# Reordering the turn of a sparse graph layer on four engines

## The chip, the core and the metric

The kernel runs on one core of one Trainium2 chip. The metric is the device time of one execution in microseconds (us), with the inputs in device memory at the start and the output written back at the end.

## What is computed

`x` is [4096, 128], `adj` a random [4096, 4096] matrix of zeros and ones with about two ones in a row. The first layer is a graph attention with four heads and self loops, the second a normalised graph convolution; each is followed by a residual sum and a layer norm without parameters.

```python
Wh = (x @ W.T).reshape(n, 4, 32)
e = leaky_relu(score_l[:, :, None] + score_r.T[None, :, :], 0.2)
alpha = softmax(where(adj + I > 0, e, -inf), axis=2)
x = layernorm(x + elu(einsum('nhm,mhd->nhd', alpha, Wh)))
A2 = adj + 2 * I;  dis = rsqrt(sum(A2, axis=1))
x = layernorm(x + relu((A2 * dis[:, None] * dis[None, :] @ x) @ W1.T + b))
```

## The kernel before, in words

The kernel reads all 64 MB of `adj` once, finds the ones in it, and then works on lists of edges. The 4096 rows are cut into 8 panels of 512 rows (`PANELS`), and each panel is loaded in 8 pieces of 1 MB (`LOADS`) into the 8 slots of a ring. A slot is loaded again for the next panel as soon as TensorE has read it; SyncE issues these loads in order, and at most three are under way at a time.

Names of the steps, with their engines:

- `pack(q, k)` (TensorE, 16 matmuls) turns load k of panel q into words of 16 bits in `ps_words`; `code()` ahead of k = 0 clears and marks them. ScalarE's `words(q)` copies them to `words_sb`.
- `find(q)` (VectorE, some 40 small operations) takes the largest words, peels up to three ones from each and makes the sorted keys of each row and its `degree`. In its middle TensorE's `firsts(q)` sums the degrees over the rows ahead (`ps_first`), and `find` goes on with `off_middle`.
- ScalarE's `distances(q)` and VectorE's `place(q)` make the matrix `spread`, with which TensorE's `hand_out(q)` hands out rows to edges. ScalarE copies the result to `edge_data`.
- `index(q)` (VectorE) makes `starts` and `all_idx`. GpSimd then issues nine indirect gathers (128 rows of 544 bytes each) and makes 4 of the 9 selection tiles (`choose`, L323); VectorE makes the other 5 in `selects(q)`. TensorE's `turn_starts(q)` transposes `starts`; ScalarE copies it to `starts_t`.
- `scores(q)` (VectorE) works on the gathered rows. It makes `best`, which TensorE transposes in `turn_best(q)`, and runs two scans; `turn_back(q)` brings the result back. `weigh(q)` makes the scores, which ScalarE exponentiates (`prob`), and multiplies the gathered rows by them.
- `add_up(q)` (TensorE, 30 float32 matmul instructions) sums the weighted rows to the nodes in `att_out`.
- `attend(q)` (VectorE) divides; ScalarE's `elu_exp(q)` exponentiates; `moment(q)` (VectorE) adds x, which TensorE has transposed in `turn_x(q)`, and makes the moments. `root_var(q)` on ScalarE makes the reciprocal deviation. `norm(q)` on ScalarE scales the panel twice: `scaled`, which it stores to device memory, and `hidden`. `count_words(q)` (L622) and `root_degree(q)` (L636, L638) are two more ScalarE steps on panel q.

An engine works through its queue in order and waits on semaphores for the others. All of it is written out as turns: in turn q each engine runs the first steps of panel q, the middle ones (`scores`, `weigh`, `add_up`) of panel q-1 and the last ones (`attend`, `moment`, scaling) of panel q-2, while TensorE packs panel q+1. `alternate` weaves Python generators: one step of each in turn, up to its `yield`; `in_turn` runs them one behind the other. `mark` and `settle` count a semaphore of the engine, so that an operation waits for the result of an earlier one.

In turn 8 there is no panel to find. VectorE checks the limits (`bad`, L1042 to L1050), and TensorE waits for this (`bad_ready`), then runs 14 matmuls without use (`keep_warm`) ahead of `turn_best(7)`. Behind turn 9 the second layer gathers the stored rows with 72 indirect DMAs and multiplies; the change doesn't touch it. A second path (`general_path`) for dense inputs isn't taken.

## Time and profile before

| | us |
|---|---|
| median of 3 executions (lowest to highest) | 414.09 (413.56 to 414.95) |
| the profiled execution's own time | 413.53 |
| its span, first to last instruction | 411.5 |
| words(1) to words(2) on ScalarE (turn 1) | 25.73 |
| words(6) to words(7) (turn 6) | 30.73 |
| words(7) to the second layer | 62.14 |
| the second layer | 111.7 |

Busy time of each engine in the span, from the head of the page:

| engine | busy us | share of the span |
|---|---|---|
| TensorE matmul | 223.3 | 54% |
| VectorE | 211.4 | 51% |
| ScalarE | 122.4 | 30% |
| GpSimd | 175.1 | 43% |

A turn is counted here from the start of ScalarE's first copy of the words of one panel to the start of the same copy for the next. In the rows below PE is TensorE, DVE VectorE, ACT ScalarE, POOL GpSimd; ACTq is ScalarE's queue; the number in brackets at the end of a row is the idle time of the engine just ahead of it and what ended it. L numbers are lines of the kernel before.

### The profile page before, as it was taken

The page shows a single profiled execution, that of the slowest core. Times are in us where ns is not written, and L with a number is a line of the kernel's source. Part 1 is how long each engine was busy: PE and PEld are TensorE (multiplying, and loading weights), DVE is VectorE, ACT ScalarE, POOL GpSimd, SP SyncE. Part 2 cuts the span into 40 slices and gives each one's busy share as a digit, 9 for nine tenths or more (in the row PEclk, how much of TensorE's full clock was granted, in tenths as well). Part 3 has the DMA queues.
Part 4 walks back from the last instruction along what each step waited for, and adds up shares of the span by engine and source line. Part 5 has one row for each costly group of instructions (what it writes and reads, how often), then busy time and mean ns, then how long its engine had stood idle before and what let it go on. Part 6 is the DMA issues. An engine that isn't in the chain of part 4 may idle for free.

```text
span 411.5 us, 6520 instructions
## 1 busy us (share of the span) xinstructions
PE 223.3 (54%) x2275; PEld 183.1 (44%) x2280; DVE 211.4 (51%) x1062; ACT 122.4 (30%) x301; POOL 175.1 (43%) x180
## 2 busy tenths in 40 slices
PE   5852453816716716716716714737056796887840
PEld 2741333715715715715715704625025574665630
DVE  0114727575575575575575586573740555463220
ACT  3321414015215215215215217130230233342122
POOL 0000073480480480380480480570067777777710
PEclk9985555575575575575575575559756979698895
DMA  6999999999984984984980110120012323233311
GB/s 237 429 421 423 425 417 419 423 413 408 419 328 174 417 314 165 402 340 178 416 311 2 47 41 26 29 59 0 1 51 51 78 60 95 56 80 77 78 45 29
DMA packets 21769, 86.26 MB, mean 210 GB/s; under 512 B 4066, under 2 KB 8675, under 8 KB 13539
## 3 DMA queue, kind: packets, MB, share of 16 engines
q1 hardware_dynamic: 9938, 69.44, 41.5%
q0 software_dynamic: 4608, 9.74, 8.9%
q10 hardware_dynamic: 7186, 6.62, 4.8%
q8 instruction: 19, 0.31, 0.3%
q14 instruction: 18, 0.15, 0.1%
HBM read 79.36 MB, written 6.42 MB: 208 GB/s over the span
## 4 chain that ended last, share of the span: by engine, by line
DVE 24%; PE 19%; POOL 17%; ACT 15%; DMA 14%; issue 8%; SPq 1%; ACTq 0%; POOLq 0%; DVEq 0%
POOL s_ring L366 17%; DMA s_ring<-adj_cols 13%; PE s_ps_att L476 11%; ACT s_distance L631 4%; DVE s_top L797 3%; ACT s_scaled L658 3%; PE s_ps_x L462 3%; PE s_ps_words L392 2%; ACT s_hidden L665 2%; ACT s_sign L622 2%; DVE s_att_exp L1008 1%; ACT s_att_exp L643 1%; DVE s_att L998 1%; DVE s_att L1013 1%; DVE s_stats L1017 1%
## 5 line engine op out<-in xcount | busy, mean ns | idle before, releaser
L353 POOL DMA_INDIRECT s_gathered<-table_rows,s_all_idx x72 | 75.3, 1046 | 170.9 <-DVE s_all_idx L905 135.9
L366 POOL DMA_INDIRECT s_ring<-scaled_rows,s_all_idx x72 | 70.6, 981 | 46.1 <-DMA scaled_rows<-s_scaled 24.5
L462 PE MATMUL s_ps_x<-s_cst,s_x_t 128*128 128x128 f32 x64 | 16.6, 441 | 65.2 <-DVE s_moments L1022 65.2
L476 PE MATMUL s_ps_att<-s_gathered,s_select 128*128 128x136 f32 x240 | 44.5, 366 | 2.8 <-DVE s_gathered L966 2.8
L476 PEld LDWEIGHTS s_ps_att<-s_gathered,s_select 128*128 128x128 f32 x240 | 43.1, 272 | 3.7 <-issue 3.7
L392 PE MATMUL s_ps_words<-s_pack_w,s_ring 128*128 128x8 bf16 x1024 | 34.4, 168 | 18.4 <-DMA s_ring<-adj_cols 18.4
L462 PEld LDWEIGHTS s_ps_x<-s_cst,s_x_t 128*128 128x128 f32 x64 | 14.3, 328 | 65.9 <-DVE s_moments L1022 65.9
L574 PE MATMUL s_ps_att<-s_ring 128*128 128x256 f32 (+1 forms) x144 | 34.1, 389 | 17.3 <-DMA s_ring<-scaled_rows,s_all_idx 17.1
L392 PEld LDWEIGHTS s_ps_words<-s_pack_w,s_ring 128*128 128x128 bf16 x1024 | 31.1, 102 | 26.4 <-DMA s_ring<-adj_cols 21.1
L797 DVE MAX8 s_top<-s_words_sb 128x8 f32<-128x128 f32 x64 | 13.6, 280 | 50.7 <-ACT s_words_sb L616 50.7
L574 PEld LDWEIGHTS s_ps_att<-s_ring 128*128 128x128 f32 x144 | 26.7, 213 | 26.8 <-DMA s_ring<-scaled_rows,s_all_idx 23.6
L1077 DVE SCALAR_TENSOR_TENSOR s_att<-s_ps_seg,s_dis,s_bias_sb 128x128 f32<-128x128 f32 x32 | 9.0, 344 | 55.0 <-PE s_ps_seg L553 55.0
L631 ACT ACTIVATE s_distance<-s_cst,s_off_middle 128x512 f16<-128x512 f32 (+1 forms) x32 | 19.6, 683 | 33.2 <-DVE s_off_middle L846 33.2
L323 POOL TENSOR_SCALAR s_select<-s_cst,s_edge_data 128x256 f32<-128x256 f32 (+1 forms) x32 | 29.0, 917 | 0.3
L616 ACT ACTIVATE s_words_sb<-s_ps_words 128x512 f32<-128x512 f32 x16 | 8.7, 594 | 60.7 <-PE s_ps_words L392 60.7
L484 PE MATMUL s_ps_words<-s_row_data,s_ones_w 128*128 128x512 bf16 x77 | 22.0, 437 | 1.2 <-issue 1.2
L420 PE MATMUL s_ps_edge<-s_row_data,s_spread 128*128 128x26 bf16 x120 | 10.6, 183 | 18.9 <-DVE s_spread L875 18.9
L564 PE MATMUL s_ps_att<-s_two_ident,s_scaled 128*128 128x128 f32 x64 | 12.7, 365 | 12.5 <-ACT s_scaled L705 12.5
L323 DVE TENSOR_SCALAR s_ring<-s_cst,s_all_row 128x256 f32<-128x256 f32 (+1 forms) x72 | 19.2, 349 | 0.0
L420 PEld LDWEIGHTS s_ps_edge<-s_row_data,s_spread 128*128 128x128 bf16 x120 | 9.8, 104 | 19.5 <-DVE s_spread L875 19.5
L564 PEld LDWEIGHTS s_ps_att<-s_two_ident,s_scaled 128*128 128x128 f32 x64 | 11.9, 278 | 12.7 <-ACT s_scaled L705 12.7
L643 ACT ACTIVATE s_att_exp<-s_att 128x512 f32<-128x512 f32 x8 | 5.0, 630 | 41.7 <-DVE s_att L998 41.7
(169 smaller groups left out, 464.2 us busy)
## 6 DMA issues: line engine op xcount, KB each, us to landing
s_ring<-adj_cols SPq DMA_DIRECT2D x64, 1024.0 KB, 8.4
table_rows<-s_table ACTq DMA_DIRECT2D x4, 544.0 KB, 17.1
s_x_t<-x_cols SPq DMA_DIRECT2D x4, 512.0 KB, 7.8
scaled_rows<-s_scaled ACTq DMA_DIRECT2D x8, 256.0 KB, 4.9
out<-s_result ACTq DMA_DIRECT2D x8, 256.0 KB, 2.4
s_gathered<-table_rows,s_all_idx POOLq DMA_INDIRECT x72
s_ring<-scaled_rows,s_all_idx POOLq DMA_INDIRECT x72, 2.6
s_cst<-consts SPq DMA_DIRECT2D x1, 212.5 KB, 2.9
```

Source lines behind the costliest of these rows:

```text
L323: eng.tensor_scalar(out_cols[:, 0:hi - lo], cst[:, C_ROWS + lo:C_ROWS + hi], row, None, ALU.is_equal)\
L353: pool.indirect_dma_start(out=gathered[:, half, c, :], out_offset=None, in_=table_rows, in_offset=bass.IndirectOffsetOnAxis(ap=all_idx[:, ...
L366: pool.indirect_dma_start(out=rows2[:, q, c, :], out_offset=None, in_=scaled_rows, in_offset=bass.IndirectOffsetOnAxis(ap=all_idx[:, q, c: ...
L392: ins = nc.tensor.matmul(ps_words[:, j, w:w + BWORDS], lhsT=values[:, b, j * P:(j + 1) * P, 1], rhs=pack_w[:], start=False, stop=True, ski ...
L420: nc.tensor.matmul(edge_out[:, c, :], lhsT=rows, rhs=row_data[:, t, 0:TAKEN], start=(j == TILES_OF[c][0]), stop=True, skip_group_check=True)
L462: ins = nc.tensor.matmul(ps_x[:, j * D:(j + 1) * D], lhsT=x_t[:, t * P:(t + 1) * P], rhs=cst[:, C_IDENT:C_IDENT + P], start=True, stop=True)
L476: ins = nc.tensor.matmul(att_out[:, j // 2, j % 2, :], lhsT=select_cols(half, c, j), rhs=gathered[:, half, c, :], start=(c == WINDOW[j][0] ...
L484: nc.tensor.matmul(ps_words[:, 0:2, :].rearrange("p j w -> p (j w)"), lhsT=ones_w[:], rhs=row_data[:].rearrange("p t s -> p (t s)")[:, 0:B ...
L564: nc.tensor.matmul(out_cols[:, j * P:(j + 1) * P], lhsT=scaled[:, half, j, :], rhs=two_ident[:], start=(j == 0), stop=True, skip_group_che ...
L574: ins = nc.tensor.matmul(out_cols[:, cols], lhsT=rows2[:, q, c, :], rhs=select2[:, q % SELECTS, c, 0:len(TILES_OF[c]) * P], start=False, s ...
L631: nc.scalar.activation(distance[:, j, 0:(hi - lo) * P], cst[:, C_EDGES + lo * P:C_EDGES + hi * P], ACT.Abs, bias=off_middle[:, j:j + 1]).t ...
L797: nc.vector.max(top[:, 0, j, 8 * s:8 * s + 8], words_sb[:, j, s * WORDS // 2:(s + 1) * WORDS // 2]).then_inc(words_read, 1)
```

## The change

The steps themselves stay; their order on TensorE, VectorE and ScalarE is another.

- VectorE: `find(q)` runs alone, then `place(q)`, then `attend(q-2)`, then `index(q)` alone, and then `moment(q-2)` woven with `scores(q-1)` and `weigh(q-1)`. In `find` one `yield` goes, in `scores` four are added.
- TensorE: `firsts(q)` stands behind `pack(q+1, 0)`; `hand_out(q)` behind `pack(q+1, 1)`; `turn_x(q-2)` behind `hand_out(q)` in place of `turn_x(q-1)` at the head of the turn; `turn_starts(q)` ahead of `turn_best` and `turn_back`; packs 4 to 7 behind these; and `add_up(q-1)` behind the last pack.
- ScalarE: the copy to `edge_data` stands right behind `distances(q)`; `norm` is split into `scale_out` and `hide`, with the copy to `starts_t` between them; `count_words(q)` and `root_degree(q)` close the turn.

```diff
--- before.py
+++ after.py
@@ -514,36 +514,34 @@
             pe.wait_ge(proj_saved, BLOCKS // PAIR)
             pe.wait_ge(bias_saved, 1)
 
-            for q in range(PANELS + 1):
-                if q >= 1:
-                    turn_x(q - 1)
-                pack(q + 1, 0) if q < PANELS else None
+            for q in range(PANELS + 2):
                 if q < PANELS:
+                    pack(q + 1, 0)
                     firsts(q)
-                    for k in (1, 2):
+                    pack(q + 1, 1)
+                    hand_out(q)
+                if q >= 2:
+                    turn_x(q - 2)
+                if q < PANELS:
+                    for k in (2, 3):
                         pack(q + 1, k)
-                    hand_out(q)
-                    pack(q + 1, 3)
+                    turn_starts(q)
                 if q == PANELS:
                     pe.wait_ge(bad_ready, 1)
                     nc.tensor.matmul(ps_first[0:1, 0:1], lhsT=bad_row[:], rhs=cst[:, C_ROWS:C_ROWS + 1], start=True,
                                      stop=True).then_inc(bad_summed, 1)
                     pe.wait_ge(words_copied, 2 * PANELS)
                     keep_warm(14)
-                if q >= 1:
+                if 1 <= q <= PANELS:
                     turn_best(q - 1)
                     turn_back(q - 1)
                 if q < PANELS:
-                    pack(q + 1, 4)
-                    turn_starts(q)
-                    pack(q + 1, 5)
+                    for k in (4, 5, 6, 7):
+                        pack(q + 1, k)
                 if q == PANELS:
                     keep_warm(4)
-                if q >= 1:
+                if 1 <= q <= PANELS:
                     add_up(q - 1)
-                if q < PANELS:
-                    for k in (6, 7):
-                        pack(q + 1, k)
 
             def lin(q):
 
@@ -649,7 +647,7 @@
                 act.wait_ge(act_stat, q + 1)
                 nc.scalar.activation(rstd[:], log_var[:], ACT.Exp, scale=-0.5).then_inc(rstd_done, 1)
 
-            def norm(q):
+            def scale_out(q):
 
                 half = q % 2
                 wait(act, scaled_stored[half], 16 * (q // 2))
@@ -661,36 +659,40 @@
                 act.wait_ge(scaled_ready, TILES * q + TILES)
                 act.dma_start(scaled_rows.rearrange("(q p j) d -> p q (j d)", q=PANELS, p=P)[:, q, :],
                               scaled[:, half, :, :].rearrange("p j d -> p (j d)")).then_inc(scaled_stored[half], 16)
+
+            def hide(q):
+
                 for j in range(TILES):
-                    nc.scalar.activation(hidden[:, TILES * q + j, :], att[:, half, j, :], ACT.Identity,
+                    nc.scalar.activation(hidden[:, TILES * q + j, :], att[:, q % 2, j, :], ACT.Identity,
                                          scale=rstd[:, j:j + 1], bias=off_mean[:, j:j + 1]).then_inc(hidden_ready, 1)
 
             for q in range(PANELS + 2):
                 if q < PANELS:
                     words(q)
+                    distances(q)
+
+                    act.wait_ge(edges_spread, q + 1)
+
+                    wait(act, weighted, CHUNKS // BATCH * (q - 1))
+                    wait(act, share_ready, SHARE * (q - 1))
+                    nc.scalar.activation(edge_data[:, q % 2, :, :], edge_out, ACT.Copy).then_inc(edges_saved, 1)
                 if q >= 2:
                     elu_exp(q - 2)
                     root_var(q - 2)
-                if q < PANELS:
-                    distances(q)
-                    count_words(q)
-                    root_degree(q)
-                if q >= 2:
-                    norm(q - 2)
-                if q < PANELS:
-
-                    act.wait_ge(edges_spread, q + 1)
-
-                    wait(act, weighted, CHUNKS // BATCH * (q - 1))
-                    wait(act, share_ready, SHARE * (q - 1))
-                    nc.scalar.activation(edge_data[:, q % 2, :, :], edge_out, ACT.Copy).then_inc(edges_saved, 1)
                 if 1 <= q <= PANELS:
                     act.wait_ge(score_ready, q)
                     nc.scalar.activation(prob[:], score[:], ACT.Exp).then_inc(score_exp, 1)
+                if q >= 2:
+                    scale_out(q - 2)
                 if q < PANELS:
                     act.wait_ge(starts_turned, q + 1)
                     wait(act, scanned, q)
                     nc.scalar.activation(starts_t[:], starts_out, ACT.Copy).then_inc(starts_saved, 1)
+                if q >= 2:
+                    hide(q - 2)
+                if q < PANELS:
+                    count_words(q)
+                    root_degree(q)
 
             for half in range(2):
                 act.wait_ge(scaled_stored[half], 16 * PANELS // 2)
@@ -840,7 +842,6 @@
                 gated()
                 mark(*(nc.vector.match_replace(rest_keys[:, j, :], keys[:, j, 0:8], every[j], 0.0)
                        for j in range(TILES)))
-                yield
                 dve.wait_ge(first_done, q + 1)
                 a = ps_first[:, 0:TILES]
                 nc.vector.scalar_tensor_tensor(out=off_middle[:], in0=a, scalar=-2.0, in1=degree[:, of(q)],
@@ -927,17 +928,21 @@
                 mark(nc.vector.tensor_tensor(score[:, 0, :, :], data[:, :, LEFT:LEFT + HEADS], r, ALU.add),
                      nc.vector.tensor_tensor(score[:, 1, :, :], data[:, :, LEFT:LEFT + HEADS],
                                              data[:, :, LEFT + HEADS:TAKEN], ALU.add))
+                yield
                 settle()
                 mark(nc.vector.scalar_tensor_tensor(out=score[:], in0=score[:], scalar=SLOPE, in1=score[:],
                                                     op0=ALU.mult, op1=ALU.max))
+                yield
                 dve.wait_ge(starts_saved, q + 1)
                 dve.wait_ge(best_turned, q + 1)
                 mark(nc.vector.tensor_tensor_scan(so_far[:, 0:LONG - 1], starts_t[:, 0:LONG - 1],
                                                   seg_out[:, 0:LONG - 1], -FAR, ALU.add, ALU.max))
+                yield
                 settle()
                 nc.vector.tensor_tensor_scan(greatest[:, LONG - 2:HALO - 1:-1], starts_t[:, LONG - 1:HALO:-1],
                                              so_far[:, LONG - 2:HALO - 1:-1], -FAR, ALU.add, ALU.max)\
                     .then_inc(scanned, 1)
+                yield
 
             def weigh(q):
 
@@ -1032,8 +1037,13 @@
                     .then_inc(mean_ready, 1)
 
             for q in range(PANELS + 2):
-                alternate(*([find(q)] if q < PANELS else []),
-                          *([in_turn(attend(q - 2), moment(q - 2))] if q >= 2 else []))
+                if q < PANELS:
+                    alternate(find(q))
+                    place(q)
+                if q >= 2:
+                    alternate(attend(q - 2))
+                if q < PANELS:
+                    alternate(index(q))
                 if q == PANELS:
                     mark, settle = running(dve, vec_flag)
                     cut = [bad[:, k * BLOCKS:(k + 1) * BLOCKS] for k in range(3)]
@@ -1048,12 +1058,8 @@
                     mark(nc.vector.tensor_tensor(missed, found[:], signs[:], ALU.not_equal))
                     settle()
                     nc.vector.tensor_reduce(bad_row[:], bad[:], AX_X, ALU.add).then_inc(bad_ready, 1)
-                if q < PANELS:
-                    place(q)
-                if 1 <= q <= PANELS:
-                    scores(q - 1)
-                alternate(*([index(q)] if q < PANELS else []),
-                          *([weigh(q - 1)] if 1 <= q <= PANELS else []))
+                alternate(*([moment(q - 2)] if q >= 2 else []),
+                          *([in_turn(scores(q - 1), weigh(q - 1))] if 1 <= q <= PANELS else []))
                 if q < PANELS:
                     selects(q)
             dve.wait_ge(bad_summed, 1)
```

## Rows read from the trace of the kernel before

**Rows 1.** Busy time by stretch: turns 1 and 6, turns 7 and 8 with what follows them

```profile
57.97:83.70 25.73, 16.51 (x231) 14.58 (x231) 16.36 (x86) 5.99 (x13) 12.03 (x12) 0.54 1.01 419
...
206.93:237.66 30.73, 16.03 (x231) 14.27 (x231) 19.60 (x105) 10.19 (x24) 13.08 (x14) 0.61 0.30 107
237.66:299.80 62.14, 24.41 (x166) 19.46 (x167) 39.98 (x180) 19.29 (x47) 21.00 (x22) 0.67 0.11 29
```

**Rows 2.** Chain that ended last, in order of time: start us, us, what

```profile
216.71 2.08 PE s_ps_x L462 x8
...
260.45 6.37 PE s_ps_att L476 x30
```

**Rows 3.** VectorE in order of time, turns 0 and 1; idle time before in brackets

```profile
36.36 1.64 DVE L797 MAX8 s_top<-s_words_sb 128x8 f32<-128x128 f32 x8 [11.14 <-ACT s_words_sb L616]
...
43.07 0.15 DVE L846 SCALAR_TENSOR_TENSOR s_off_middle<-s_ps_first,s_degree 128x4 f32<-128x4 f32 x1
...
47.99 0.18 DVE L885 TENSOR_TENSOR s_edge_pos<-s_cst,s_edge_data 128x9 f32<-128x9 f32 x1 [1.85 <-ACT s_edge_data L686]
...
49.63 0.16 DVE L910 COPY s_all_row<-s_edge_data 128x9 f32<-128x9 f32 x1
...
58.71 1.65 DVE L797 MAX8 s_top<-s_words_sb 128x8 f32<-128x128 f32 x8 [7.62 <-ACT s_words_sb L616]
...
66.78 0.15 DVE L846 SCALAR_TENSOR_TENSOR s_off_middle<-s_ps_first,s_degree 128x4 f32<-128x4 f32 x1
...
68.75 1.11 DVE L875 TENSOR_SCALAR s_spread<-s_distance,s_degree 128x384 bf16<-128x384 f16 x4
```

**Rows 4.** GpSimd in order of time, turn 1

```profile
61.77 3.62 POOL L323 TENSOR_SCALAR s_select<-s_cst,s_edge_data 128x128 f32<-128x128 f32 x4
```

**Rows 5.** VectorE in order of time, turn 8 and behind it

```profile
266.84 0.17 DVE L984 TENSOR_TENSOR s_quotient<-s_ps_att,s_alone 128x16 f32<-128x16 f32 x1 [4.43 <-PE s_ps_att L476]
...
270.15 0.69 DVE L1008 SCALAR_TENSOR_TENSOR s_att_exp<-s_att_exp,s_ps_x 128x512 f32<-128x512 f32 x1 [0.76 <-ACT s_att_exp L643]
...
272.61 0.38 DVE L1022 BATCH_NORM_AGGREGATE s_moments<-s_stats 128x2 f32<-128x6 f32 x4
...
275.70 0.27 DVE L1050 TENSOR_REDUCE s_bad_row<-s_bad 128x1 f32<-128x112 f32 x1
...
281.56 0.48 DVE L935 TENSOR_TENSOR_SCAN s_so_far<-s_starts_t,s_ps_seg 36x159 f32<-36x159 f32 x1 [5.01 <-PE s_ps_seg L438]
282.06 0.45 DVE L938 TENSOR_TENSOR_SCAN s_greatest<-s_starts_t,s_so_far 36x143 f32<-36x143 f32 x1
...
283.47 0.23 DVE L954 TENSOR_TENSOR s_score<-s_score,s_shift 128x72 f32<-128x72 f32 x1
...
288.75 0.17 DVE L984 TENSOR_TENSOR s_quotient<-s_ps_att,s_alone 128x16 f32<-128x16 f32 x1 [2.96 <-PE s_ps_att L476]
```

**Rows 6.** ScalarE in order of time, turn 6

```profile
222.97 1.13 ACT L622 ACTIVATE s_sign<-s_words_sb,s_eps 128x1024 bf16<-128x1024 f32 x1
...
224.52 1.63 ACT L658 ACTIVATE s_scaled<-s_att,s_off_mean_dis,s_rstd_dis 128x128 f32<-128x128 f32 x4
...
226.56 1.65 ACT L665 ACTIVATE s_hidden<-s_att,s_off_mean,s_rstd 128x128 f32<-128x128 f32 x4 [0.41 <-ACT s_scaled L658]
...
229.79 0.26 ACT L689 ACTIVATE s_prob<-s_score 128x72 f32<-128x72 f32 x1 [1.33 <-DVE s_score L954]
```

**Rows 7.** TensorE in order of time, turn 1

```profile
66.38 0.59 PE L392 MATMUL s_ps_words<-s_pack_w,s_ring 128*128 128x8 bf16 x16 [0.66 <-DMA s_ring<-adj_cols]
...
71.63 0.30 PE L434 MATMUL s_ps_seg<-s_cst,s_best 128*36 128x16 f32 x2
...
72.19 0.29 PE L438 MATMUL s_ps_seg<-s_cst,s_best 128*36 128x16 f32 x2
```

**Rows 8.** TensorE in order of time, turn 8

```profile
285.00 3.71 PE L476 MATMUL s_ps_att<-s_gathered,s_select 128*128 128x136 f32 x30 [1.06 <-DVE s_gathered L966]
```

**Rows 9.** ScalarE's queue in order of time, behind turn 8

```profile
297.70 0.33 ACTq L662 DMA_DIRECT2D scaled_rows<-s_scaled  x1
```

More of the change, by code:

```diff
@@ L670, in _ @@
                     words(q)
-                if q >= 2:
-                    elu_exp(q - 2)
-                    root_var(q - 2)
-                if q < PANELS:
                     distances(q)
-                    count_words(q)
-                    root_degree(q)
-                if q >= 2:
-                    norm(q - 2)
-                if q < PANELS:
                     act.wait_ge(edges_spread, q + 1)
@@ L686, in _ @@
                     nc.scalar.activation(edge_data[:, q % 2, :, :], edge_out, ACT.Copy).then_inc(edges_saved, 1)
+                if q >= 2:
+                    elu_exp(q - 2)
+                    root_var(q - 2)
                 if 1 <= q <= PANELS:
@@ L1034, in _ @@
             for q in range(PANELS + 2):
-                alternate(*([find(q)] if q < PANELS else []),
-                          *([in_turn(attend(q - 2), moment(q - 2))] if q >= 2 else []))
+                if q < PANELS:
+                    alternate(find(q))
+                    place(q)
+                if q >= 2:
+                    alternate(attend(q - 2))
+                if q < PANELS:
+                    alternate(index(q))
                 if q == PANELS:
```

## The prediction

> **What bounds the kernel now.** I read the cut into stretches first. Turn 1 takes 25.73 us at 419 GB/s [rows 1]. From the end of it (83.70) to 237.66 there are five turns in 153.96, that is 30.79 each; in the last no engine is busy for more than 19.60 of its 30.73 [rows 1]. The 8 MB of loads and 0.63 MB of gathers of a turn would take 21.5 at 419 GB/s. So nothing is full there: a loop of waits sets the turn. The chain that ended last shows the loop. The words of a panel are copied when its last pack is done; that pack stands behind `add_up`, about 6 (6.37 in turn 7); `firsts` stands behind `turn_x`, 2.08, which waits until `moment`, woven into `find`, has ended [rows 2]. `find` alone, up to `off_middle`, takes 6.71 (36.36 to 43.07) with GpSimd idle, and 8.07 (58.71 to 66.78) in turn 1, where GpSimd makes its selection tiles from 61.77 on for 3.62 [rows 3, 4]. In a full turn it is woven with `attend` and `moment`. And between `distances` and the copy to `edge_data` ScalarE runs L622, the roots and both scalings: from 222.97 to 228.2 [rows 6]. Turns 7 and 8 and the end of panel 7 take 60.04, from 237.66 to the last store at 297.70 [rows 1, 9]; the second layer behind it isn't touched.
>
> **The new turn, step by step**, from the start of the words' copy on ScalarE.
> - Copy to the first MAX8: 0.74 (57.97 to 58.71) [rows 1, 3].
> - `find` to `off_middle`: bounds 6.71 and 8.07 [rows 3]. GpSimd now makes its tiles from about 1.4 to 5.1 of this turn: `all_idx` at 15.7 (below), 12.2 for the gathers (index end of turn 0 at 49.6 to 61.77) [rows 3, 4] and a little for a slow first one, less a turn. In turn 1 the same 3.62 cost 1.36. Here some 2.7 of it meets the small operations behind the MAX8: I take 1.1, so 7.8. `firsts` waits no longer than before: `add_up` ends near 1.9, the marks and pack 0 near 3.5, and the degrees come at about 6.
> - `off_middle` to the end of `place`: 3.08 (66.78 to 69.86) [rows 3].
> - `attend`: 2.55 (266.84 to 269.39, where the 0.76 idle ahead of 270.15 begins) [rows 5]. It covers `hand_out` and the copy to `edge_data`, which took 1.85 of VectorE's idle time in turn 0 [rows 3]. That idle time is the cost of `hand_out` if the cover goes.
> - `index`: 1.8 (47.99 to 49.79) [rows 3]. It ends at 16.0 with the starts.
> - `moment` woven with `scores`: `moment` alone runs 2.84 from its first operation to the end of its aggregates (270.15 to 272.99) [rows 5]. The four small operations of `scores` and the second scan (0.45) come on top, the first scan fits in its gaps: 3.7 to the end of the scans. TensorE has by then done `hand_out` (end near 13.1), `turn_x` 2.1 [rows 2], packs 2 and 3 (0.6 each at most), and `turn_starts` and `turn_best` (the same three transposes; 71.63 to 72.48 for one) [rows 7], so `best_turned` comes at about 18.1 and the first scan starts at about 18.5: no wait, by 0.4.
> - End of the scans to the scores: 1.2 (282.51 to 283.70) [rows 5], but in turn 8, where TensorE is faster: its `add_up` takes 3.71 there and 6.37 in turn 7 [rows 2, 8]. I add 0.2: 1.4. The scores stand at 21.2.
> - What is late next is ScalarE. Behind the scores it runs `prob` 0.3; `scale_out` with its store 2.0 (224.52 to 226.56); `starts_t` 0.3 (a copy like `prob`); `hide` 1.6; L622 and the two roots 1.6 (222.97 to 224.52) [rows 6]: 5.8, and then the words' copy. The packs are done at 20.0 (scans) + 0.7 + 4 x 0.5 = 22.7, and VectorE at 24.5. So words that are packed at 22.7 wait for ScalarE until 27.0.
>
> The sum: 0.74 + 7.8 + 3.08 + 2.55 + 1.84 + 3.7 + 1.4 + 5.8 = 26.9, with a semaphore's 0.1: 27.0 against 30.79. `add_up` costs nothing: it runs from 22.5 to at most 28.9, beside ScalarE's end and the next `find`; if that cover went, it would be up to 6.4 per turn. Nor does the `yield` that goes: it hands over to nothing. All DMAs keep their queues: SyncE's 64 loads, GpSimd's 9 gathers a panel (the 5 selections of VectorE are behind `weigh` as before), ScalarE's store. The store now stands behind `prob` and ahead of `starts_t`, and its issue is in the 2.0.
>
> **Turn 1** has no panel q-2. VectorE: `place` ends at 69.86, the edges come 1.85 later, `index` 1.84 to 73.5, `scores` with `turn_best` 2.4 to 75.9, scores at 77.3, and ScalarE is free for words at 79.5. But the loads end later. Pack 2 waited for its load until 66.38 [rows 7], and 8 MB of loads with 0.63 MB of gathers at 419 GB/s are 2.7 a load [rows 1]: five more end at 79.9, packed at 80.4. Words(2) start at 80.4, not 83.70: 3.3 gained. The next panel's last load lands by the same rate at 101.3; pack 7 wants it at 103. It fits, barely; from there the loads get ahead (22 us of transfers in 27).
>
> **Turns 2 to 6**: 5 x (30.79 - 27.0) = 19.0 gained.
>
> **Turns 7 and 8.** Scores(6) stand at 21.2 behind words(7), `add_up(6)` starts 1.3 later (283.70 to 285.00) [rows 5, 8] and takes 6.37 [rows 2]: 28.8. `attend(6)` 2.6: 31.4. The check of limits 1.7: 33.1. It no longer has `moment(6)` ahead of it. From its end to the first scan 5.6 (275.97 to 281.56), `keep_warm(14)` within it; from there to the scores 2.1 [rows 5], and 0.2 for the woven steps of `moment(6)`: 41.0. `add_up(7)` 1.3 and 3.71 [rows 8]: 46.1. From `attend(7)` to the store 8.95 (288.75 to 297.70) [rows 5, 9]; `turn_x(7)` now stands behind `add_up(7)` and takes up to 2.1, within the 3.3 to its reader. Together 55.0 against 60.04: 5.0 gained. The gathered rows of panel 7 are there by 30.5.
>
> In all 3.3 + 19.0 + 5.0 = 27.3. The profiled execution had 411.5 in its span and 413.53 as its time: 384.2 and 386.2. The median of the runs was 0.56 above that execution: **387** (386.8).
>
> **A rule against the change.** The rows show what GpSimd's tiles do to `find`: 8.07 instead of 6.71 [rows 3, 4]. The Trainium skill (SBUF — State Buffer, "SBUF: two separate sides") calls the port pair of VectorE and GpSimd an exclusive lock, held for a whole instruction, under which the loser fully blocks. The trace agrees that they disturb each other, but VectorE lost 1.36 of 3.62, not all of it. The result that full blocking would give is the second rival.
>
> **The rivals.**
> 1. **Loads hold the turn.** Packs 4 to 7 come in one bunch at the end, and packs 2 and 3 late, so six loads are asked for within 7 us, and the gathers run at the same time. `turn_starts` and `turn_best` stand behind pack 3 in TensorE's queue, so a late load stops VectorE's scan. For it: turn 1 ran at 419 GB/s, and panel 3 fits by 2 us only. Against it: a later turn has 27 us for 21.5 of transfers. At 1.5 us a turn: 387 + 7.5 = 394.5. Chance 0.10.
> 2. **GpSimd's tiles stop `find` in full.** All 3.6 are lost instead of 1.1, six times over: 387 + 15 = 402. Against it: turn 1 [rows 3, 4]. Chance 0.07.
> 3. **`find` is hardly disturbed** (6.7) and the weaving is as tight as the operations: 26.0 a turn, 387 - 6.5 = 380.5. Chance 0.10.
> 4. **Slower.** A ring of waits: load into slot 3, pack 3, `turn_best`, scans, packs 4 to 7, next loads. It decides once a turn is longer than 30.79 + (3.3 + 5.0)/5 = 32.4, that is if slot 3's load landed over 32 us behind its issue at about 16. At 33 a turn the time is 417. Against it: loads that TensorE waited for in turn 1 came 0.66 late [rows 7]. Chance 0.03.
> 5. **It does nothing**, as ScalarE's work behind the scores gives all back. It needs 5.4 more there than the rows have, in every turn: 414. Chance 0.02.
>
> The forecast itself has 0.68, with 382 to 392 as its own range: `find` from 6.71 to 8.07 is -1.1 to +0.3 a turn, times six, and each of the eight other terms may be off by a tenth or two. The range of 379 to 396 holds the forecast, rivals 1 and 3, and leaves out the others. Faster by over 0.3% (1.2 us, about what a measurement of this kernel can tell from no change) 0.95, within it 0.02, slower 0.03.
>
> **What would show it right or wrong.** Turns 2 to 6 near 27.0. The copy of the words ends a wait for nothing of TensorE: L622 and the roots run up to it, and the last pack has been done for some 4 us. `find` runs 7 to 8 us without `attend` inside. No load is waited for after turn 2. `turn_best` is done before the first scan wants it. In turn 8 the check of limits ends near 33 behind words(7). It would be wrong most of all if TensorE's queue (pack 3 or slow transposes) came late to `turn_best`, or if GpSimd's tiles cost more at their new place.

## The result

| | us |
|---|---|
| before, median of 4 executions | 414.06 (413.56 to 414.95) |
| changed, median of 4 executions | 386.3 (383.17 to 390.69) |
| ratio | 0.930, 95% interval 0.921 to 0.939 |
| forecast | 387 (379 to 396) |
| profiled execution of the changed kernel, span and time | 381.1, 383.17 |

The ratio is that of the mean times and leaves out the execution of 390.69, which counts as slow because it took over 1.5% longer than the fastest one. A second job ran the changed kernel unedited on another chip: 382.38, ratio 0.923 (0.918 to 0.928). The changed kernel's executions spread more (383 to 391 in the first job) than those of the kernel before. The shares of the gain below come from the profiled execution of the first job. From here on an L number is a line of the kernel whose trace is shown.

Busy time by stretch of the changed kernel; the stretches are turn 1, turn 6, and turns 7 and 8 with what follows them, up to the second layer, as in [rows 1]. The columns are the stretch, its length, the busy time of TensorE's matmuls, its weight loads, VectorE, ScalarE and GpSimd, then TensorE's granted clock, the busy share of the DMA engines, and GB/s:

```profile
59.69:80.98 21.29, 8.87 (x194) 7.22 (x195) 16.01 (x81) 5.79 (x13) 9.28 (x10) 0.50 1.01 403
...
187.32:213.99 26.67, 16.17 (x233) 14.89 (x233) 21.78 (x105) 10.09 (x25) 12.26 (x14) 0.56 0.45 156
213.99:270.25 56.26, 25.38 (x187) 21.42 (x187) 41.51 (x184) 19.87 (x51) 17.05 (x19) 0.71 0.10 28
```

Turn 1 takes 21.29 instead of 25.73, turn 6 takes 26.67 instead of 30.73, and VectorE's busy time in it rose from 19.60 to 21.78. Part of that is what GpSimd's tiles hold up: without them (e3 below) it is 21.34, although VectorE then makes four selections more, which take 0.95.

ScalarE at the end of turn 6, which answers to [rows 6]:

```profile
206.68 0.30 ACT L646 ACTIVATE s_log_var<-s_moments,s_eps 128x4 f32<-128x4 f32 x1 [4.31 <-DVE s_moments L1027]
...
208.43 0.26 ACT L684 ACTIVATE s_prob<-s_score 128x72 f32<-128x72 f32 x1 [1.22 <-DVE s_score L959]
208.60 1.64 ACT L656 ACTIVATE s_scaled<-s_att,s_off_mean_dis,s_rstd_dis 128x128 f32<-128x128 f32 x4
...
210.69 0.30 ACT L690 ACTIVATE s_starts_t<-s_ps_first 36x160 f32<-36x160 f32 x1 [0.46 <-ACT s_scaled L656]
210.90 1.63 ACT L666 ACTIVATE s_hidden<-s_att,s_off_mean,s_rstd 128x128 f32<-128x128 f32 x4
212.44 1.13 ACT L620 ACTIVATE s_sign<-s_words_sb,s_eps 128x1024 bf16<-128x1024 f32 x1
...
213.99 1.07 ACT L614 ACTIVATE s_words_sb<-s_ps_words 128x512 f32<-128x512 f32 x2
```

From the exponent of the scores (208.43) on there is one queue: `prob`, `scale_out`, `starts_t`, `hide`, L620 (the count) and, in 0.4, the roots (not shown); then at 213.99 the words of panel 7, with no idle time ahead of them. TensorE's last four packs for them ended at 209.5:

```profile
207.60 1.87 PE L392 MATMUL s_ps_words<-s_pack_w,s_ring 128*128 128x8 bf16 x64
```

So words that are packed wait 4.5 for ScalarE, as forecast.

VectorE in the same turn, which answers to [rows 3]:

```profile
188.05 1.64 DVE L799 MAX8 s_top<-s_words_sb 128x8 f32<-128x128 f32 x8 [2.99 <-ACT s_words_sb L614]
189.72 0.84 DVE L805 TENSOR_SCALAR s_power<-s_top 128x64 int32<-128x64 int32 x1
...
190.55 0.91 DVE L811 CAST s_whole<-s_top 128x64 int32<-128x64 f32 x1
191.50 0.23 DVE L817 TENSOR_TENSOR s_top<-s_top,s_power 128x64 f32<-128x64 f32 x1
191.64 0.19 DVE L820 TENSOR_SCALAR s_high<-s_whole 128x64 int32<-128x64 int32 x1
191.74 0.38 DVE L821 TENSOR_SCALAR s_low<-s_whole 128x64 int32<-128x64 int32 x1
...
196.18 0.15 DVE L847 SCALAR_TENSOR_TENSOR s_off_middle<-s_ps_first,s_degree 128x4 f32<-128x4 f32 x1
...
199.17 0.17 DVE L989 TENSOR_TENSOR s_quotient<-s_ps_att,s_alone 128x16 f32<-128x16 f32 x1
...
201.62 0.18 DVE L886 TENSOR_TENSOR s_edge_pos<-s_cst,s_edge_data 128x9 f32<-128x9 f32 x1
...
203.25 0.16 DVE L911 COPY s_all_row<-s_edge_data 128x9 f32<-128x9 f32 x1
...
206.56 0.42 DVE L942 TENSOR_TENSOR_SCAN s_greatest<-s_starts_t,s_so_far 36x143 f32<-36x143 f32 x1
...
208.16 0.23 DVE L959 TENSOR_TENSOR s_score<-s_score,s_shift 128x72 f32<-128x72 f32 x1
...
210.41 1.33 DVE L323 TENSOR_SCALAR s_select<-s_cst,s_edge_data 128x256 f32<-128x256 f32 x5
```

`find` runs from 188.05 to 196.18, 8.13. `place` ends at 199.26, `attend` begins at 199.17, while the last operation of `place` is still running, `index` at 201.62, and its last operation starts at 203.25; the scans end at 206.98, the scores at 208.39. The selections end at 211.74, and VectorE idles until the words come.

### The profile page after: what moved, and what is told of

Read it like the earlier page. It is cut to its first block, busy times and chain, and to the rows that moved or that the text cites. A ratio compares the mean times of both kernels' runs of the same rounds, so it can differ in the third digit from the quotient of the medians.

```text
span 381.1 us, 6521 instructions
## 1 busy us (share of the span) xinstructions
PE 216.3 (57%) x2275; PEld 179.9 (47%) x2280; DVE 223.1 (59%) x1062; ACT 121.6 (32%) x301; POOL 168.7 (44%) x180
## 4 chain that ended last, share of the span: by engine, by line
DVE 37%; POOL 18%; DMA 16%; issue 10%; ACT 9%; PE 6%; SPq 1%; ACTq 0%; POOLq 0%; DVEq 0%
POOL s_ring L366 18%; DMA s_ring<-adj_cols 14%; DVE s_top L799 3%; PE s_ps_att L476 3%; ACT s_scaled L656 3%; DVE s_power L805 2%; DVE s_spread L876 2%; ACT s_hidden L666 2%; DVE s_att L1003 2%; ACT s_sign L620 1%; DVE s_rest_keys L843 1%; DVE s_top L817 1%; DVE s_att L995 1%; DVE s_stats L1022 1%; DVE s_att_exp L1013 1%
## 5 line engine op out<-in xcount | busy, mean ns | idle before, releaser
L353 POOL DMA_INDIRECT s_gathered<-table_rows,s_all_idx x72 | 70.7, 983 | 147.4 <-DVE s_all_idx L906 115.6
L476 PE MATMUL s_ps_att<-s_gathered,s_select 128*128 128x136 f32 x240 | 46.4, 378 | 4.0 <-DVE s_gathered L971 4.0
L476 PEld LDWEIGHTS s_ps_att<-s_gathered,s_select 128*128 128x128 f32 x240 | 45.1, 282 | 4.8 <-issue 4.8
L572 PE MATMUL s_ps_att<-s_ring 128*128 128x256 f32 (+1 forms) x144 | 31.9, 373 | 20.1 <-DMA s_ring<-scaled_rows,s_all_idx 20.1
L392 PE MATMUL s_ps_words<-s_pack_w,s_ring 128*128 128x8 bf16 x1024 | 33.0, 168 | 16.4 <-DMA s_ring<-adj_cols 16.3
L572 PEld LDWEIGHTS s_ps_att<-s_ring 128*128 128x128 f32 x144 | 25.3, 203 | 29.0 <-DMA s_ring<-scaled_rows,s_all_idx 26.2
L323 POOL TENSOR_SCALAR s_select<-s_cst,s_edge_data 128x256 f32<-128x256 f32 (+1 forms) x32 | 27.2, 864 | 0.3
L401 PE MATMUL s_ps_first<-s_degree_w,s_before_w 128*128 128x4 bf16 x8 | 1.5, 184 | 29.9 <-DVE s_degree_w L832 29.9
L728 ACT ACTIVATE s_agg_cols<-s_ps_att 128x512 f32<-128x512 f32 x8 | 4.8, 597 | 38.1 <-PE s_ps_att L572 38.1
L401 PEld LDWEIGHTS s_ps_first<-s_degree_w,s_before_w 128*128 128x128 bf16 x8 | 0.8, 103 | 30.6 <-DVE s_degree_w L832 30.6
```

Source lines behind the costliest of these rows:

```text
L323: eng.tensor_scalar(out_cols[:, 0:hi - lo], cst[:, C_ROWS + lo:C_ROWS + hi], row, None, ALU.is_equal)\
L353: pool.indirect_dma_start(out=gathered[:, half, c, :], out_offset=None, in_=table_rows, in_offset=bass.IndirectOffsetOnAxis(ap=all_idx[:, ...
L392: ins = nc.tensor.matmul(ps_words[:, j, w:w + BWORDS], lhsT=values[:, b, j * P:(j + 1) * P, 1], rhs=pack_w[:], start=False, stop=True, ski ...
L476: ins = nc.tensor.matmul(att_out[:, j // 2, j % 2, :], lhsT=select_cols(half, c, j), rhs=gathered[:, half, c, :], start=(c == WINDOW[j][0] ...
L572: ins = nc.tensor.matmul(out_cols[:, cols], lhsT=rows2[:, q, c, :], rhs=select2[:, q % SELECTS, c, 0:len(TILES_OF[c]) * P], start=False, s ...
```

## Where the time went

| stretch | before | changed | gained | forecast |
|---|---|---|---|---|
| start to words(1) | 57.97 | 59.69 | -1.7 | 0 |
| turn 1 | 25.73 | 21.29 | 4.4 | 3.3 |
| turns 2 to 6 | 153.96 | 133.01 | 20.95 | 19.0 |
| words(7) to the last store of the layer | 60.04 | 53.45 | 6.6 | 5.0 |
| from there to the end | 113.80 | 113.66 | 0.1 | 0 |
| span | 411.5 | 381.1 | 30.4 | 27.3 |

The first two rows belong together. In the profiled execution words(1) start 1.7 later, for their last pack waited for its load until 59.07; words(2) start at 80.98 against the forecast of 80.4. The 1.7 is not the change's doing: in the other profiles below, of the changed kernel and of its variants, words(1) start between 57.9 and 59.1 (59.7 in e2) and words(2) between 79.5 and 81.5, but for e2.

Turns 7 and 8: VectorE, which answers to [rows 5], and the last store, which answers to [rows 9]:

```profile
243.50 0.17 DVE L989 TENSOR_TENSOR s_quotient<-s_ps_att,s_alone 128x16 f32<-128x16 f32 x1 [4.72 <-PE s_ps_att L476]
...
246.94 0.27 DVE L1060 TENSOR_REDUCE s_bad_row<-s_bad 128x1 f32<-128x112 f32 x1
...
251.15 0.48 DVE L938 TENSOR_TENSOR_SCAN s_so_far<-s_starts_t,s_ps_seg 36x159 f32<-36x159 f32 x1 [1.50 <-PE s_ps_seg L438]
...
258.48 0.17 DVE L989 TENSOR_TENSOR s_quotient<-s_ps_att,s_alone 128x16 f32<-128x16 f32 x1 [2.96 <-PE s_ps_att L476]
```

```profile
267.44 0.33 ACTq L660 DMA_DIRECT2D scaled_rows<-s_scaled  x1
```

Behind words(7) at 213.99 `attend(6)` starts 29.5 later (forecast 28.8), the check of limits is done at 33.2 (33.1), the first scan comes at 37.2 (38.7), `attend(7)` at 44.5 (46.1), the store at 53.45 (55.0). The 1.5 that the forecast has too much lies between the check and the scan. TensorE there, which answers to [rows 8]:

```profile
243.30 1.05 PE L462 MATMUL s_ps_x<-s_cst,s_x_t 128*128 128x128 f32 x8
...
247.62 2.97 PE L484 MATMUL s_ps_words<-s_row_data,s_ones_w 128*128 128x512 bf16 x13 [0.16 <-issue]
```

The transposes of x take 1.05 here, not 2.08 [rows 2], and the run of matmuls without use 2.97, not 4.44. The same two before:

```profile
273.05 2.08 PE L462 MATMUL s_ps_x<-s_cst,s_x_t 128*128 128x128 f32 x8 [6.24 <-DVE s_moments L1022]
...
276.55 4.44 PE L484 MATMUL s_ps_words<-s_row_data,s_ones_w 128*128 128x512 bf16 x13 [0.33 <-issue]
```

Two stretches of each kernel show the clock; the columns are busy time of the engines, then the granted TensorE clock, first changed, then before:

```profile
243.30:245.40 2.10, 1.05 (x10) 0.86 (x8) 1.80 (x6) 0.00 (x0) 2.10 (x3) 1.00 0.12 21
246.80:250.80 4.00, 3.37 (x19) 1.66 (x21) 2.82 (x12) 0.12 (x1) 0.00 (x0) 1.00 0.00 0
```

```profile
273.00:275.20 2.20, 2.08 (x8) 1.78 (x8) 1.57 (x8) 1.25 (x4) 2.20 (x4) 0.50 0.19 32
276.50:281.00 4.50, 4.45 (x15) 1.63 (x15) 0.05 (x1) 1.65 (x4) 0.00 (x0) 0.67 0.16 58
```

In the changed kernel `turn_x(6)` follows `add_up(6)` without a gap, at the upper level of the clock (1.00, 2.4 GHz). Before, TensorE had been idle for 6 us ahead of it and was at the lower level (0.50, 1.2 GHz), and it rose only within the run of matmuls: it was 0.50 up to 279.5 and 1.00 behind that.

## The experiments

Each ran beside the kernel before; the turn is turn 6 (words(6) to words(7)), `find` is the time from its first MAX8 to `off_middle` in a turn of that profile. The first four ran on one chip, the next four on a second, the last four on a third.

| kernel | median us | ratio to before (95%) | turn 6 | `find` |
|---|---|---|---|---|
| before | 414.1 | | 30.73 | woven |
| a0, changed, again | 382.38 | 0.923 (0.918 to 0.928) | 26.66 | 8.13 |
| e1, count early | 377.82 | 0.912 (0.908 to 0.916) | 25.70 | 8.74 |
| e6, short tail | 366.08 | 0.883 (0.879 to 0.887) | 23.33 | 7.86 |
| e7, short tail, no GpSimd tiles | 363.14 | 0.878 (0.874 to 0.882) | 23.15 | 6.69 |
| e2, add_up ahead of packs 6, 7 | 391.94 | 0.944 (0.940 to 0.948) | 27.31 | 6.71 |
| e3, no GpSimd tiles | 374.41 | 0.903 (0.900 to 0.906) | 25.26 | 6.70 |
| e4, attend in find | 395.37 | 0.950 (0.943 to 0.957) | 27.25 | 9.24 with attend |
| e5, moment in one piece | 390.81 | 0.944 (0.938 to 0.951) | 27.65 | 6.71 |
| e8, count early, no tiles | 367.08 | 0.886 (0.883 to 0.890) | 23.69 | 6.70 |
| e9, tiles ahead of gathers | 379.47 | 0.914 (0.909 to 0.920) | 25.84 | 6.71 |
| e10, short tail, tiles first | 365.73 | 0.879 (0.875 to 0.884) | 23.29 | 6.96 |
| b1, before with add_up last | 406.5 | 0.984 (0.979 to 0.990) | 28.71 | woven |

### The changed kernel again (a0)

> The changed kernel once more, unedited, for its spread and as the neighbour of the next three on the same chip. The turns from 2 to 6 were 26.7 us in its profile. If its executions differ by where the loads stand, this profile shows another time in turn 0 or 1 and the same 26.7 behind it; if they differ in every turn, the 26.7 moves. Time 383 to 391.

Every turn is the same as in the first profile to 0.02; words(1) to words(2) as well. The executions of this job lie between 381.1 and 384.8, and their median of 382.38 just below the 383 to 391 expected. What made two of the first job's executions 388.6 and 390.7 no profile shows; it stays open.

### Is it ScalarE's queue? (e1, e6)

```diff
--- e1: count early
                     words(q)
                     distances(q)
+                    count_words(q)
+                    root_degree(q)
                     act.wait_ge(edges_spread, q + 1)
...
                     hide(q - 2)
-                if q < PANELS:
-                    count_words(q)
-                    root_degree(q)
--- e6: short tail
                     words(q)
+                    count_words(q)
+                if q >= 3:
+                    hide(q - 3)
+                if q < PANELS:
                     distances(q)
+                    root_degree(q)
...
-                if q >= 2:
-                    hide(q - 2)
-                if q < PANELS:
-                    count_words(q)
-                    root_degree(q)
+            hide(PANELS - 1)
--- both, and in e7, e8 and e10: TensorE in turn 8, ahead of the matmul on bad_row
+                    pe.wait_ge(starts_saved, PANELS)
```

The added wait in turn 8 only keeps `ps_first`, which that matmul overwrites, until ScalarE has copied the starts from it.

> ScalarE's count of the words and the two roots (1.6 us) stand behind the distances instead of at the end of the turn, where ScalarE waits 1.9 us for the edges. Theory A (ScalarE's queue behind the scores sets the turn; packs and VectorE are ready some 2 to 4 us earlier): the turn falls from 26.7 to 25.1, in all 6 x 1.6 = 9.6 us less. Theory B (the turn is set by TensorE's last pack or by VectorE's own queue): no change.

> ScalarE's hide goes behind the words of the next turn too, beside the count; the roots go behind the distances. Behind the scores ScalarE has only prob, scale_out and the starts left (2.5 us). Theory A: the turn is then set by VectorE's selections (end at 24.4 behind the words, next MAX8 right behind): 23.7 a turn, 18 us less in all, near 368. The loads then need 22 of 23.7 us, so theory L (loads hold the next turn) would show waits for the ring and a turn of 24.5 or more. Theory B: no change from 26.7.

Both shorten the turn, so ScalarE's queue was what set it: by 1.0 in e1 and by 3.3 in e6, which is 0.883 of the time of before. In e6 VectorE has hardly any slack left: its selections end at 197.5, where the next MAX8 begins. In e1 0.6 of the expected 1.6 is missing. VectorE and GpSimd in its turn 6:

```profile
182.50 1.65 DVE L799 MAX8 s_top<-s_words_sb 128x8 f32<-128x128 f32 x8 [1.42 <-ACT s_words_sb L615]
...
191.24 0.15 DVE L847 SCALAR_TENSOR_TENSOR s_off_middle<-s_ps_first,s_degree 128x4 f32<-128x4 f32 x1
```

```profile
184.74 3.37 POOL L323 TENSOR_SCALAR s_select<-s_cst,s_edge_data 128x128 f32<-128x128 f32 x4
```

`find` takes 8.74, not 8.13: the tiles begin 2.24 behind the first MAX8 (in the changed kernel 0.67) when the MAX8 operations are over; in the changed kernel the first tile (188.72 to 189.35) falls on these and costs nothing.

### GpSimd's tiles (e3, e8, e9)

```diff
--- e3 (and in e8 on top of e1, in e7 on top of e6)
-SHARE = 4
+SHARE = 0
--- e9 (on the changed kernel) and in e10 on top of e6; GpSimd
-                pool.wait_ge(idx_ready, q + 1)
+                pool.wait_ge(edges_saved, q + 1)
                 wait(pool, att_summed, q - 1)
+                for c in range(SHARE):
+                    choose(nc.gpsimd, select[:, half, c, :], c, edge_data[:, half, c, ROW:ROW + 1], share_ready)
+                pool.wait_ge(idx_ready, q + 1)
...
-                for c in range(SHARE):
-                    choose(nc.gpsimd, select[:, half, c, :], c, edge_data[:, half, c, ROW:ROW + 1], share_ready)
```

> GpSimd makes no selection tiles, VectorE makes all nine behind weigh, where it has 2 us to spare. If the tiles disturb find as in turn 1 of the kernel before, find falls from 8.1 to 6.7 and the turn from 26.7 to 25.3: 8 us less in all. If they cost nothing there: no change.

> Count and roots behind the distances as in e1, and no tiles on GpSimd as in e3. In e1 the turn fell to 25.70 only, not 25.1, and find took 8.74 instead of 8.13. Theory G (the turn came nearer to GpSimd's tiles, which take back 0.6 of the 1.6): without the tiles find takes 6.70 and the turn is 25.26 - 1.6 = 23.7. Theory B (0.6 of ScalarE's 1.6 had never been on the path): 24.3.

> The changed kernel with GpSimd's four tiles ahead of its nine gathers, right behind the edges. Theory G: find is left alone (6.70 instead of 8.13) and the gathers, 1.8 us later, still land well before the next turn wants them; the tiles now run beside attend's end and index, which may lose some of it. 25.3 a turn if they lose nothing, 26.7 if they lose the same 1.4. 0 to 8 us less in all.

e3 and e8 came out as expected if the tiles disturb `find`, to 0.05: 25.26 and 23.69. So the tiles cost the changed kernel 1.4 a turn, and the 0.6 missing in e1 was theirs. e9 gained 0.8 of the 1.4. VectorE in its turn 5, `off_middle` and three operations of `index`, and the tiles:

```profile
165.59 0.15 DVE L848 SCALAR_TENSOR_TENSOR s_off_middle<-s_ps_first,s_degree 128x4 f32<-128x4 f32 x1
...
171.66 0.56 DVE L895 TENSOR_TENSOR s_edge_keys<-s_edge_data,s_edge_mask 128x144 f32<-128x144 f32 x1
172.14 0.40 DVE L896 TENSOR_SCALAR s_counts<-s_edge_pos 128x9 f32<-128x9 f32 x1
172.21 0.33 DVE L899 TENSOR_SCALAR s_starts<-s_edge_prod 128x36 f32<-128x36 f32 x1
```

```profile
170.57 3.73 POOL L323 TENSOR_SCALAR s_select<-s_cst,s_edge_data 128x128 f32<-128x128 f32 x4 [10.03 <-ACT s_edge_data L679]
```

`find` is down to 6.71, and `index` lost some 0.6 (its product at 171.66 takes 0.56, without tiles 0.31). The tiles take something wherever VectorE works on small operations.

### The short tail with and without tiles (e7, e10)

> As the short tail, and GpSimd makes no selection tiles: VectorE makes all nine, 1.0 us more behind weigh. If GpSimd's tiles cost find 1.4 us (8.1 instead of 6.7) the turn is 23.7 + 1.0 - 1.4 = 23.3, unless loads hold it; if they cost find nothing it is 24.7.

> The short tail of e6 with the tiles ahead of the gathers. e6 had 23.33 a turn with find at 7.86. If index and moment lose nothing: 23.33 - 1.16 = 22.2, where VectorE's own queue and the loads (22 us of transfers a turn) are both full; theory L (loads) then shows 22.5 or more with waits for the ring. Near 358 to 361.

e7 is the fastest version that ran: 363.14, a ratio of 0.878. Its turn of 23.15 is VectorE's own queue; the nine selections are followed by the next MAX8 with no idle time:

```profile
171.19 2.28 DVE L323 TENSOR_SCALAR s_select<-s_cst,s_edge_data 128x128 f32<-128x128 f32 x9
173.39 1.63 DVE L801 MAX8 s_top<-s_words_sb 128x8 f32<-128x128 f32 x8
```

e10 missed: 23.29, hardly less than e6, though `find` fell by 0.9. `index` and the products and selections behind it took the rest back, since here every us of VectorE counts. In its median, 365.73, it is likewise level with e6 and not near the expected 358 to 361. TensorE waited half a us for a load, too, ahead of the last pack for words(6):

```profile
170.56 0.59 PE L393 MATMUL s_ps_words<-s_pack_w,s_ring 128*128 128x8 bf16 x16 [0.55 <-DMA s_ring<-adj_cols]
```

That pack was done at 171.15, and ScalarE began words(6) at 171.86: the loads are not yet what holds this turn, but they are within 1 us of it.

### The change's own parts, undone one by one (e2, e4, e5)

```diff
--- e2, TensorE
-                    for k in (4, 5, 6, 7):
+                    for k in (4, 5):
                         pack(q + 1, k)
                 if q == PANELS:
                     keep_warm(4)
                 if 1 <= q <= PANELS:
                     add_up(q - 1)
+                if q < PANELS:
+                    for k in (6, 7):
+                        pack(q + 1, k)
--- e4, VectorE
+                alternate(*([find(q)] if q < PANELS else []),
+                          *([attend(q - 2)] if q >= 2 else []))
                 if q < PANELS:
-                    alternate(find(q))
                     place(q)
-                if q >= 2:
-                    alternate(attend(q - 2))
--- e5, VectorE
-                alternate(*([moment(q - 2)] if q >= 2 else []),
-                          *([in_turn(scores(q - 1), weigh(q - 1))] if 1 <= q <= PANELS else []))
+                alternate(*([moment(q - 2)] if q >= 2 else []))
+                alternate(*([in_turn(scores(q - 1), weigh(q - 1))] if 1 <= q <= PANELS else []))
```

> add_up goes back ahead of packs 6 and 7; all else as changed. It starts at 22.2 behind the words and takes 5.7, the two packs 1.0: the words wait until 28.9 instead of 26.7. Theory A (ScalarE's tail hides all but the last part of it): 2.3 a turn, 14 us more in all. The rival (add_up behind the last pack is worth its whole 5.7 a turn): 34 us more.

> attend is woven into find again instead of standing between place and index. Theory: find grows by some 2.0 to 2.5, attend's 2.55 leaves the place where it covers hand_out, and 1.85 idle for the edges comes back: 1.3 to 1.8 a turn, 8 to 11 us more in all. The rival (attend costs the same wherever it stands): no change.

> moment runs in one piece ahead of scores instead of woven with it. moment alone takes 3.7 with its wait for the reciprocal root, then scores waits about 1 for the transposed best: the scans end at about 6.1 behind index instead of 3.3, 2.8 a turn, 17 us more in all. The rival (VectorE has slack before the next words, so it is hidden): no change.

All three made turn 6 longer, each by less than expected: 0.65 instead of 2.3, 0.6 instead of 1.3 to 1.8, 1.0 instead of 2.8. In e2 and e5 the difference is one number: a longer turn puts the tiles under the first MAX8 operations or ahead of them, and `find` falls from 8.13 to 6.71. 0.65 + 1.42 is 2.1, not far from the 2.3 expected; 1.0 + 1.42 is 2.4, and in e5 the scans end 6.0 behind the end of `index` instead of 3.6, the same 2.4. In e4 the woven pair takes 9.24, 1.1 more than `find` alone, and the place that `attend` left, 2.45, is mostly filled by a wait of 1.85 for the edges: 4.92 instead of 5.44 from `off_middle` to `index`.

e4's turn 2 took 31.93. In it VectorE waited:

```profile
DVE s_quotient L989 <- PE s_ps_att L476: 4.8, 1, 4.8
```

`attend`, inside `find`, stands in the queue ahead of work on which the turn depends, and waits for `add_up`, which has just begun.

Turn 6 alone doesn't give the time. The medians of e2, e4 and e5 lie 9.6, 13.0 and 8.4 above the 382.38 of a0, where 14, 8 to 11 and 17 were expected, so in all e4 cost more than expected. Part of this lies outside the later turns:

- e2's turn 1 took 28.20, not 21.29. There is no panel q-2 yet, so ScalarE has no scaling to do and nothing hides `add_up`: it ran for 6.30 from 80.83 on, ahead of the last two packs. This is what its place behind the packs is worth where no other queue covers it.
- Turn 2 took 31.93 in e4 and 29.34 in e5, against 26.27 in the changed kernel.
- Behind words(7) TensorE's clock differed. In the changed kernel the run of matmuls without use took 2.97 and `add_up(7)` 3.71, both at a granted clock of 1.00. In e4 they took 4.88 (0.65) and 6.60 (0.55), some 4.7 more together; in e5 `add_up(7)` took 5.38 (0.68).

### One part of the change alone (b1)

```diff
+                if q < PANELS:
+                    for k in (6, 7):
+                        pack(q + 1, k)
                 if q == PANELS:
                     keep_warm(4)
                 if q >= 1:
                     add_up(q - 1)
-                if q < PANELS:
-                    for k in (6, 7):
-                        pack(q + 1, k)
```

> The kernel before with one part of the change alone: add_up behind the last pack. Theory O (the parts need each other): the words are ready some 5.5 us earlier, but attend, woven into find, waits in VectorE's queue for add_up, as it did for 4.8 us in turn 2 of e4; only the first MAX8 operations get ahead: 29.4 instead of 30.8 a turn, 8 us less in all. The rival (each part stands alone, and add_up is off the path): 25 to 26 a turn, 30 us less.

The turns from 2 to 6 are 28.7 to 29.9, 29.2 in the mean, and the time 0.984 of before. VectorE in its turn 6:

```profile
198.39 0.87 DVE L797 MAX8 s_top<-s_words_sb 128x8 f32<-128x128 f32 x4
202.06 0.17 DVE L984 TENSOR_TENSOR s_quotient<-s_ps_att,s_alone 128x16 f32<-128x16 f32 x1 [2.81 <-PE s_ps_att L476]
```

The first MAX8 operations run at 198.39, then VectorE idles for 2.81 until `add_up` is done. The 5.6 that `add_up` takes off the path of the words come back in a longer woven `find` (16.0 instead of 12.7 in turn 6, the 2.81 among it), but for 1.6. The move by itself pays little. Which other part of the change it needs is not shown: `attend` inside `find` alone doesn't spoil it, for e4 has that and is at 0.950.

## Why the prediction was right

The forecast was 387; the profiled execution came out 3.1 below its 384.2 for the span, the median 0.7 below the 387. That the median came so close is partly luck: it holds executions of 388.6 and 390.7 for which no cause was found, and the same kernel's median in the second job was 382.38, 4.6 below.

- **The turn**: 26.67 measured, 27.0 forecast; `find` was 0.33 over and the other terms 0.66 under in all, so the errors partly cancel. Copy to MAX8 0.73 (0.74). `find` 8.13 (7.8). `off_middle` to the end of `place` 3.08 (3.08). `attend` to `index` 2.45 (2.55). `index` 1.8 (1.84). To the end of the scans 3.6 (3.7). To the scores 1.4 (1.4). ScalarE's rest 5.6 (5.8). The order of what is late, VectorE, then ScalarE, with TensorE's last pack 4.5 ahead, was as forecast, and e1 and e6 show that ScalarE's work behind the scores set the turn. The working puts the end of the scans at 20.0 for TensorE's packs, where its own sum gives 19.7; measured were 19.7, and nothing hung on it.
- **`add_up` costs nothing**: it ran from 209.7 on, beside ScalarE's tail and the next MAX8, and e2 shows what it costs ahead of the packs: 6.9 in turn 1, where nothing covers it (the forecast had up to 6.4 for that), and 0.65 in turn 6.
- **GpSimd's tiles**: in the right place, undersized: 1.42 against 1.1. It was the least certain term. The forecast went by turn 1 of the kernel before, 1.36 for 3.62 of tiles. Measured were 1.42 for the 2.38 of tiles that fell behind the MAX8 operations, and in e1 2.03 for 3.37. e3 confirms the 1.42 to 0.05 a turn; e9 and e10 show that part of it moves rather than goes.
- **Turn 1 and the loads**: words(2) at 80.98 against 80.4. The turn ended with the loads as well as with ScalarE: the last pack ended at 80.94. Panel 3's last pack waited 0.46 for its load, at 102.74; the forecast had it fit barely. No later pack waited for a load.
- **Turns 7 and 8**: 6.6 gained instead of 5.0. The term of 5.6 from the check to the scan was taken from a TensorE at the lower level of its clock; it measured 3.9. This gain was not foreseen and depends on the clock: the run of matmuls without use (13 or 14 instructions in the traces) took 2.97 to 3.19 in the changed kernel, a0, e3, e5, e7 and e8, and 4.66 to 4.88 in e1, e2, e4, e6, e9 and e10. What decides between the two was not found. Ahead of it two errors cancel: `attend(6)` started 0.7 late, and it and the check of limits took 3.7 instead of 4.3.
- **The rivals**: loads held no turn behind turn 1 of the changed kernel. Full blocking was priced at 3.6 in `find`; it lost 1.42. The price was too high, since the tile under the MAX8 operations costs nothing: all of the rest would be 2.4. `find` was not undisturbed either (8.13, not 6.7). ScalarE's work behind the scores took 5.6, not the 11 that would have given all back. The slow ring of waits did not come up.

The differences add up: 1.1 in turn 1, 1.95 in turns 2 to 6 and 1.6 at the end on the one side, 1.7 in turn 0 on the other, which leaves the 3.1. All are small; 1.5 of that at the end is the clock's, as shown, and that of turn 0 lies within what the profiles differ by.

## What to carry to other kernels

Follow the words from one turn to the next through every queue, ScalarE's too: once the long steps are out of the way, the turn is set by whatever small work stands between the last result and the next start, and such work can go where its engine waits anyhow (e6: 16 us off the changed kernel's 382, for three steps of ScalarE moved). A move that takes work off one path pays in full only if nothing else that waits for that work stands ahead of the path in another queue (b1). And when two engines disturb each other, their phase depends on the length of the turn: an edit's gain or loss is partly returned until the disturbance is taken out (e1, e2, e5).

## What was not expected of the hardware

GpSimd's tiles stop single operations of VectorE, not VectorE as a whole. Three of the four tiles in turn 6 of the changed kernel, which answer to [rows 4]:

```profile
189.31 0.94 POOL L323 TENSOR_SCALAR s_select<-s_cst,s_edge_data 128x256 f32<-128x256 f32 x1
...
190.22 0.91 POOL L323 TENSOR_SCALAR s_select<-s_cst,s_edge_data 128x256 f32<-128x256 f32 x1
...
191.12 0.95 POOL L323 TENSOR_SCALAR s_select<-s_cst,s_edge_data 128x256 f32<-128x256 f32 x1
```

Set beside the rows of VectorE above: L805 begins at 189.72 within a tile that ends at 190.25, and takes 0.84 in place of 0.20; L811 begins at 190.55 within one that ends at 191.13, and takes 0.91; L821 begins at 191.74 and ends at 192.12, 0.05 behind the last tile's end. L817 at 191.50, with a tile under way, takes its usual 0.23, and so do the MAX8 operations at 188.05 (1.64 for eight, as without tiles). L820 at 191.64 passes in 0.19 under the same tile, though it is of the same form as L821. So an operation that is caught waits until about the tile's end or a little longer, and others pass. The Trainium skill (SBUF — State Buffer, "SBUF: two separate sides") says which are caught, those in a two-port mode or with two inputs in SBUF. The prediction left this condition out. L805, L811 and L821 have one input and could be of the first kind, though no run shows the mode. But L820 passed, which is like L821, and so did L817, with two inputs in SBUF, while another operation with two inputs, the product of `index` in e9, took 0.56 instead of 0.31. What decides is open.

TensorE's clock was at the upper level (1.00) for the transposes behind `add_up(6)`, and at the lower (0.50) in the kernel before, where they came behind 6 us without work; the same eight instructions took 1.05 and 2.08. Nor do the instructions alone fix the level: the 30 of `add_up(7)` took 3.71 (1.00) in the changed kernel and 6.60 (0.55) in e4, in both behind four matmuls without use at 1.00 and some 1.1 us of idle time.
